# Graph attention on one core: the last four row blocks of the matrix loaded through spare buffers, three of them during the first slots

## The chip, the cores and the metric

The kernel runs on one core of a Trainium2 chip. The metric is the device time of one execution in microseconds; the time before is 324.26 us, the median of three runs (324.1 to 325.0). All lines below are those of the kernel before.

## What is computed

x is 2048 x 128, adj is 2048 x 2048 (sparse, positive, with a full diagonal), W is 128 x 128 and a has 256 entries. With h = relu(layernorm(x)):

```
XW = h @ W
s_col, s_row = XW @ a[:128], XW @ a[128:]
den = exp(leaky_relu(s_row[:, None] + s_col[None, :], 0.01))
att = den / (adj @ den)
out = x + adj @ (att @ XW)
```

## The kernel before, in words

**The trick.** exp(leaky_relu(.)) has two branches, and which one holds for a pair depends only on the sum of two scores. The kernel sorts the 2048 columns by their score and deals the nodes, in the order of their own scores, into 32 slots of 126 nodes, each of which belongs to one of 16 blocks of 128 sorted columns. Then adj @ den becomes, for each block, one or more matmuls over the few nodes whose branch changes inside the block (a *slot*, weights `den_now`), and a running sum over whole blocks (the *carries*: two rows a slot, added to the table that the slots gather from).

**Buffers.** `big` holds the transposed adjacency, 16 column tiles of 2048; `ring` is four rows of 8 KB a partition, first the landing place of row blocks 8 to 11 and then, as eight half slots, that of the gathers; `table` holds XW with two score columns; `row_bc`, `reg_w`, `reg_sq` and `reg_n` are rows of 8 KB that are used for one thing after another. `adj_t` in DRAM holds the transposed adjacency, one tensor for each half of 1024 columns, with 32 further rows for the carries.

**Stages.** (1) Up to about 48 us: the sync engine issues the loads of x, W, a and row blocks 0 to 11 of adj (`load_row`, L268; blocks 0 to 7 into the right half of `big`, 8 to 11 into `ring`). TensorE makes XW and turns each row block with 16 transposes (`turn_adj`, L435), four banks at a time; ScalarE copies each bank into `big` (`copy_turned`, L686). Between the turns TensorE counts ranks from comparisons by VectorE (`count_later`, L516; `COUNTS_AFTER`). ScalarE makes the exponentials of the scores after the copy of block `EXPS_AFTER` (L731 to L734). (2) To about 78 us: ranks become sort matrices and slot numbers, mostly on VectorE in one long chain; TensorE makes the carries of the first half (L570), sorts, and spreads results. When the first eight blocks are turned, the sync engine stores the first half of the transposed adjacency to `adj_t` in eight pieces of 1 MB (L287 to L289), then loads row blocks 12 to 15 (L290) into those columns of `big` that their transposes will take, 512 B at a time. ScalarE copies the carries out of their bank and issues their store (`store_carries`, L744). (3) From 78 us: 64 slots, 32 for each half (`slots`, L606: two matmuls of 512 columns each); VectorE adds the result into `big` (`add`, L1017), later makes att (`scale`, `att`) with ScalarE's reciprocal (`inverse`, L775), TensorE multiplies att with the sorted XW (`product`, L621), and at the end with adj (`final`, L636).

**What sets the order around the change.** Each engine's order is written out by hand and semaphores join them. On the sync queue (L261 on): loads, first-half stores, rows 12 to 15, the score line (`s_line`, L294), the sorted weights' line and its broadcast (L296 to L300), the store of XW (L302), the broadcast of the score line into `row_bc` (L304), and from L306 the stores of the second half, each behind a count of slots. GpSimd issues a gather for each slot, eight ahead (`gather`, L383); the first waits for three things:

```python
            pool.wait_ge(idx_ok, 1)
            pool.wait_ge(carry_stored[0], 16)
            pool.wait_ge(adj_t_stored[0], 16 * PIECES)
```

TensorE turns block 12 at L587, between sort and slot scores (L591, which first waits for the copy of the carries, L588, as they share bank 0), block 13 at L603 ahead of slot 0, blocks 14 and 15 behind slots 0 and 1 (`H1_TURN`, L74). The carries of the second half need all 16 blocks; they follow in pairs of tiles behind slots 3 to 10 (`H1_CARRIES`, L76). Slot 0 (L606) needs the first gather, its weights (`den`, L756, on ScalarE) and two copies of spread weights (`copy_w`, L752). `keep_warm` (L439) is a filler of TensorE on zeros.

Of the kernel before, what the change touches and what calls it, by code (L numbers as in the profile page):

```python
# [17 lines left out]
BF16 = mybir.dt.bfloat16  # L18
# [3 lines left out]
P = 128  # L22
# [12 lines left out]
def build_gnn(nc, x, adj, w, a, out):  # L35
# [3 lines left out]
    T = N // P  # L39
# [15 lines left out]
                    11: (11, 12, 13, 14, 15)}  # L55
    EXPS_AFTER = 9
    RING = 4
# [15 lines left out]

    H1_TURN = {0: T - 2, 1: T - 1}  # L74
    ROW_EXP_AT = 13
    H1_CARRIES = {3 + k: (2 * k, 2 * k + 1) for k in range(T // 2)}  # L76
    H1_CARRIES_AT = 11

# [23 lines left out]
    with ExitStack() as ctx:  # L102
# [24 lines left out]
        def half_of(h, t, first=0, n=H):  # L127
# [8 lines left out]
            "p (t k n) -> p t k n", k=WSORT, n=S)  # L136
        pick_row = row_bc[:, N // 4:3 * N // 4].bitcast(BF16).rearrange("p (t r) -> p t r", r=P)
        w_bc = reg_w
# [67 lines left out]
        w_line = reg_n[0:T, N - P:N]  # L206
        s_line = row_bc[0:T, 0:P]
        in_step = den_now[:, 0:2, :].rearrange("p a b -> p (a b)").bitcast(BF16).rearrange("p (a b) -> p a b", b=S)
# [15 lines left out]
        PAD = T // 2  # L224
        carry_sb = [den_now[:, 6:8, :].rearrange("p a b -> p (a b)"), reg_sq[:, 0:Q]]
        att_sum = row_bc[:, :].rearrange("p (t f) -> p t f", f=P)
# [35 lines left out]
        def _(sp):  # L262
# [5 lines left out]
            def load_row(r):  # L268
                rows = adj[r * P:(r + 1) * P, :]
                if r < T // 2:  # L270
                    sp.dma_start(big[:, 2 * r:2 * r + 2, H:N], rows.rearrange("p (t i) -> p t i", t=2)).then_inc(
                        ld_wide[r], 16)
                elif r < T - RING:
                    sp.dma_start(ring[:, r % RING, 0:N], rows).then_inc(ld_adj[r % RING], 16)
                else:
                    sp.dma_start(big[:, :, r * P:(r + 1) * P], rows.rearrange("p (t k) -> p t k", k=P)).then_inc(
                        ld_late[r % RING], 16)

            for r in range(T - RING):
                load_row(r)  # L280

# [6 lines left out]
            for k in range(PIECES):  # L288
                store_piece(0, k)  # L289
            for r in range(T - RING, T):  # L290
                load_row(r)

            sp.wait_ge(s_line_ok, 1)
# [6 lines left out]
            sp.dma_start(w_bc[:, N // 2:N], w_line_dram[:, N // 2:N].broadcast_to((P, N // 2))).then_inc(w_loaded, 16)  # L300
            sp.wait_ge(xw_sb, XW_BANKS)
            sp.dma_start(xw_dram.rearrange("(t p) f -> p t f", p=P), table[:, :, 0:FO]).then_inc(xw_stored, 16)  # L302
            sp.wait_ge(s_stored, 16)
            sp.dma_start(row_bc[:, :], s_line_dram.broadcast_to((P, N))).then_inc(row_loaded, 16)  # L304

            sp.wait_ge(adj_sb, T * C)  # L306
            for k in range(PIECES):
                sp.wait_ge(num_done, (3 * k + 4) * HC)
                store_piece(1, k)
# [20 lines left out]
        def _(pool):  # L330
# [52 lines left out]
            def gather(g):  # L383
                h, s, k = g // S, g % S, g % HALF_RING
                if g >= HALF_RING:

                    pool.wait_ge(num_done, (g - HALF_RING + 1) * HC)
                else:

                    pool.wait_ge(adj_turned, (T - 2 * RING + k // 2 + 1) * C)  # L390
                if g == S:
                    pool.wait_ge(carry_stored[1], 16)
                    pool.wait_ge(adj_t_stored[1], 16 * PIECES)
                nc.gpsimd.indirect_dma_start(  # L394
                    out=half_slots[k], out_offset=None, in_=adj_t[h],
                    in_offset=bass.IndirectOffsetOnAxis(ap=slot_idx[:, s:s + 1], axis=0),
                    bounds_check=N + 2 * T - 1, oob_is_err=False).then_inc(gathered[k], 16)
# [4 lines left out]
            for g in range(STEPS):  # L402
                gather(g)
                if g == XW_AT:
                    pool.wait_ge(xw_stored, 16)
                    pool.wait_ge(node_sorted_ok, 1)
                if g >= XW_AT and g % 2 == 0 and g < XW_AT + 2 * T:
                    gather_xw((g - XW_AT) // 2)

        @block.tensor  # L410
        def _(pe):
            def turn_group(r, g):
# [11 lines left out]
                for k in range(G):  # L424
                    t = g * G + k
                    if r < T // 2:
                        tile = half_of(1, 2 * r + t // (T // 2), t % (T // 2) * P, P)
                    elif r < T - RING:
                        tile = ring[:, r % RING, t * P:(t + 1) * P]
                    else:  # L430
                        tile = big[:, t, r * P:(r + 1) * P]
                    last = nc.tensor.transpose(ps[:, C + g, k * P:(k + 1) * P], tile, ident[:])  # L432
                last.then_inc(adj_turned, 1)

            def turn_adj(r):  # L435
                for g in range(C):
                    turn_group(r, g)
# [100 lines left out]

            keep_warm(2, 7)
            pe.wait_ge(bound_in_ok, 1)  # L540
            nc.tensor.matmul(ps[:, 1, 0:T], ones[:], bound_in, start=True, stop=True).then_inc(bound_done, 1)
            keep_warm(2, 8)

# [42 lines left out]
            nc.tensor.transpose(ps[0:T, 1, P:2 * P], w_sorted[:], ident[:]).then_inc(w_line_turned, 1)  # L586
            turn_adj(T - 4)  # L587
            pe.wait_ge(carry_sb_ok, 1)  # L588
# [13 lines left out]
            spread(w_sorted, 1, 2, w_bc_done)  # L602
            turn_adj(T - 3)  # L603
            pe.wait_ge(w_line_ok, 1)
# [78 lines left out]
        def _(act):  # L683
# [18 lines left out]
            copy_turned(0)  # L702
            act.wait_ge(xw_sb, XW_BANKS)
            copy_turned(1)
            act.wait_ge(tri_ok, 9)
# [24 lines left out]

            for r in range(4, T - RING):  # L731
                copy_turned(r)
                if r == EXPS_AFTER:
                    exponentials()  # L734
# [9 lines left out]
            def store_carries(h, bank):  # L744
                act.wait_ge(carry_done, h + 1)
                nc.scalar.copy(carry_sb[h], ps[:, bank, 0:Q]).then_inc(carry_sb_ok, 1)
                act.wait_ge(carry_sb_ok, h + 1)
# [40 lines left out]
            copy_w(0, 2)  # L788
            copy_turned(T - 4)
            act.wait_ge(slot_s_ok, 1)  # L790
# [7 lines left out]
            for g in range(2, G):  # L798
                den(g)
            copy_turned(T - 3)  # L800
            for g in range(G, DEN_LEAD):
# [3 lines left out]
            for g in range(STEPS):  # L805
# [6 lines left out]
                if g == H1_CARRIES_AT:  # L812
                    store_carries(1, 6)
                if g == T - 1:
                    act.wait_ge(carry_stored[1], 16)
                if g >= XW_LEAD and (g - XW_LEAD) % 2 == 0 and g < XW_LEAD + 2 * T:
# [6 lines left out]
        def _(dve):  # L823
# [148 lines left out]
            V.tensor_tensor(pick_node[:, :, 0:S], in_step, by_tile(tile_skip[:], S), ALU.mult).then_inc(pick_ok, 1)  # L972
            V.tensor_scalar(pick_node[:, :, S:2 * S], in_step, prow[:], None, ALU.mult).then_inc(pick_ok, 1)
            V.tensor_tensor(pick_row, by_tile(place, P), by_block(iota_row, T), ALU.is_equal).then_inc(pick_ok, 1)
            dve.wait_ge(sorted_done, 1)
# [127 lines left out]
```

## Time and profile before

| what | value |
|---|---|
| median of the runs | 324.26 us |
| the profiled execution's own time | 325.61 us |
| its span in the trace | 323.8 us |
| TensorE matmul busy | 306.2 us (95%) |
| VectorE, ScalarE, GpSimd busy | 219.3, 185.4, 104.7 us |
| mean granted TensorE clock | 0.989 |
| DMA | 75.22 MB, mean 232 GB/s |

The span is counted from the first to the last instruction, and the 1.8 us around it belong to start and end. The profiled execution is 1.35 us slower than the median. Busy shares are means over stages that have different limits: the first 78 us hold the loads and the sort, the rest is a stream of matmuls.

### The profile page before, as it was taken

Reading aid. Unit: us, or ns where it says so; the run is one execution under the profiler, and the core shown is the slowest. Engines: PE = TensorE matmul, PEld = TensorE weight load, DVE = VectorE, ACT = ScalarE, POOL = GpSimd, SP = SyncE. Lnnn points to the kernel's source line nnn. Section 1 sums busy time; section 2 is a strip of 40 time slices with the busy share of each in tenths; the row PEclk is TensorE's granted clock in tenths of the full one; section 3 lists DMA queues with packets and bytes.
Section 4 is the critical chain, followed back from the end, with each engine's and each line's share of the span. In section 5 each row is a group of like instructions: output and inputs, shape, how many; then the busy total and the mean of one; then the engine's idle time right before and its main releaser. Section 6 shows DMA issues by size and latency. Waiting matters only on the chain.

```text
span 323.8 us, 6184 instructions
## 1 busy us (share of the span) xinstructions
PE 306.2 (95%) x2235; PEld 223.2 (69%) x2237; DVE 219.3 (68%) x326; ACT 185.4 (57%) x286; POOL 104.7 (32%) x111
## 2 busy tenths in 40 slices
PE   8999978773999998999999999999999999999996
PEld 4899965571633432566666666467777779999996
DVE  5779989950353469999999983799999887010101
ACT  1639987253621166999999951179999776000000
POOL 2010012237246567855888633435400000000000
PEclk9999999996999999999999999999999999999999
DMA  8999899999999757439989985100343366430112
GB/s 252 409 408 420 331 400 404 310 303 378 393 413 367 256 198 271 165 118 358 318 305 321 371 275 184 35 10 17 120 133 130 128 186 211 142 120 0 34 35 64
DMA packets 29611, 75.22 MB, mean 232 GB/s; under 512 B 6506, under 2 KB 13068, under 8 KB 28428
## 3 DMA queue, kind: packets, MB, share of 16 engines
q1 hardware_dynamic: 19588, 56.19, 47.7%
q0 software_dynamic: 9728, 18.37, 16.5%
q8 instruction: 18, 0.29, 0.4%
q10 hardware_dynamic: 264, 0.26, 0.2%
q14 instruction: 13, 0.11, 0.1%
HBM read 71.89 MB, written 19.15 MB: 281 GB/s over the span
## 4 chain that ended last, share of the span: by engine, by line
PE 87%; DMA 5%; DVE 4%; ACT 2%; issue 1%; DVEq 0%; POOLq 0%; ACTq 0%
PE ps L618 33%; PE ps L650 18%; PE ps L630 18%; PE ps L432 6%; PE ps L561 5%; DMA ring<-adj_t,slot_idx 2%; DMA adj_t<-den_now 2%; PE ps L449 2%; DVE big L1025 2%; ACT big L690 1%; PE ps L503 1%; PE ps L496 1%; PE ps L442 1%; PE ps L520 1%; PE ps L476 1%
## 5 line engine op out<-in xcount | busy, mean ns | idle before, releaser
L618 PE MATMUL ps<-ring,den_now 128*128 128x512 f32 x256 | 121.4, 606 | 8.1 <-DMA ring<-adj_t,slot_idx 6.2
L1025 DVE SCALAR_TENSOR_TENSOR big<-big,goes_on,ps 128x1024 f32 x64 | 81.7, 1277 | 45.1 <-PE ps L618 44.6
L394 POOL DMA_INDIRECT ring<-adj_t,slot_idx x64 | 76.6, 1197 | 71.1 <-PE ps L618 44.6
L618 PEld LDWEIGHTS ps<-ring,den_now 128*128 128x128 f32 x256 | 44.9, 192 | 55.4 <-issue 52.7
L630 PEld LDWEIGHTS ps<-table,big 128*128 128x128 f32 x512 | 61.7, 192 | 12.9 <-issue 12.7
L630 PE MATMUL ps<-table,big 128*128 128x128 f32 x512 | 62.2, 275 | 0.0
L650 PEld LDWEIGHTS ps<-row_bc,big 128*128 128x128 f32 x512 | 59.3, 192 | 2.9 <-issue 2.9
L650 PE MATMUL ps<-row_bc,big 128*128 128x128 f32 x512 | 60.6, 275 | 0.0
L768 ACT ACTIVATE den_now<-reg_w,slot_np,slot_gp 128x128 f32 x64 | 30.5, 487 | 27.9 <-PE ps L618 21.9
L782 ACT ACTIVATE reg_sq<-big 128x1024 f32<-128x1024 f32 x32 | 33.5, 1048 | 17.2 <-DVE big L1025 12.2
L1036 DVE SCALAR_TENSOR_TENSOR reg_n<-row_bc,w_inv,big 128x1024 f32<-128x1024 f32 x32 | 41.0, 1283 | 1.6
L690 ACT COPY big<-ps 128x512 f32<-128x512 f32 x64 | 32.7, 605 | 14.9 <-PE ps L432 13.1
L1044 DVE TENSOR_TENSOR big<-reg_n,reg_sq 128x1024 f32<-128x1024 f32 x32 | 39.0, 1218 | 1.0 <-ACT reg_sq L786 1.0
L784 ACT ACTIVATE reg_sq<-reg_sq,eps_col 128x1024 f32<-128x1024 f32 x32 | 36.8, 1151 | 1.0
L786 ACT ACTIVATE reg_sq<-reg_sq 128x1024 f32<-128x1024 f32 x32 | 33.9, 1059 | 1.0
L432 PE MATMUL ps<-ident,big 128*128 128x128 f32 x192 | 23.5, 277 | 1.6 <-DMA big<-in_adj 1.6
L1080 DVE TENSOR_TENSOR ring<-ps,ring 128x512 f32<-128x512 f32 (+1 forms) x5 | 2.9, 585 | 32.5 <-PE ps L650 32.5
L432 PEld LDWEIGHTS ps<-ident,big 128*128 128x128 f32 x192 | 21.5, 142 | 4.0 <-DMA big<-in_adj 1.9
L379 POOL DMA_INDIRECT table<-xw_dram,node_sorted x16 | 19.6, 1225 | 7.5 <-PE ps L618 3.8
L561 PE MATMUL ps<-big,reg_n 128*32 128x256 f32 x256 | 15.7, 382 | 0.0
L561 PEld LDWEIGHTS ps<-big,reg_n 128*32 128x32 f32 x256 | 7.8, 109 | 9.6 <-issue 6.1
L901 DVE TENSOR_SCALAR_CACHE_REDUCE reg_w<-reg_n,c_nat 128x1920 bf16<-128x1920 f32 (+7 forms) x8 | 10.7, 1341 | 0.0
(185 smaller groups left out, 171.2 us busy)
## 6 DMA issues: line engine op xcount, KB each, us to landing
adj_t<-big SPq DMA_DIRECT2D x16, 1024.0 KB, 11.7
big<-adj_t SPq DMA_DIRECT2D x32, 512.0 KB, 4.8
big<-in_adj SPq DMA_DIRECT2D x12, 1024.0 KB, 13.7
ring<-in_adj SPq DMA_DIRECT2D x4, 1024.0 KB, 19.3
reg_w<-in_x SPq DMA_DIRECT2D x2, 512.0 KB, 4.6
ring<-adj_t,slot_idx POOLq DMA_INDIRECT x64, 5.5
xw_dram<-table SPq DMA_DIRECT2D x1, 1024.0 KB, 14.9
row_bc<-s_line_dram SPq DMA_DIRECT2D x1, 1024.0 KB, 17.7
```

The source lines that it names most:

```text
L394: nc.gpsimd.indirect_dma_start(out=half_slots[k], out_offset=None, in_=adj_t[h], in_offset=bass.IndirectOffsetOnAxis(ap=slot_idx[:, s:s + ...
L432: last = nc.tensor.transpose(ps[:, C + g, k * P:(k + 1) * P], tile, ident[:])
L561: last = nc.tensor.matmul(ps[q * 2 * T:(q + 1) * 2 * T, bank, 0:Q], carry_w[:, t, :], half_of(h, t, q * Q, Q), start=(t == 0), stop=(t == ...
L618: nc.tensor.matmul(ps[:, b + c, :], den_now[:, k, :], half_slots[k][:, c * CH:(c + 1) * CH], start=True, stop=True).then_inc(num_done, 1)
L630: last = nc.tensor.matmul(ps[:, C + h * HC + k // G, k % G * P:(k % G + 1) * P], half_of(h, J, k * P, P), table[:, J, 0:FO], start=(J == 0 ...
L650: last = nc.tensor.matmul(ps[:, bank, j * P:(j + 1) * P], half_of(i // (T // 2), t, i % (T // 2) * P, P), att_sum[:, t, :], start=(t == 0 ...
L690: nc.scalar.copy(big[:, g * G:(g + 1) * G, r * P:(r + 1) * P], ps[:, C + g, :].rearrange("p (k i) -> p k i", k=G)).then_inc(adj_sb, 1)
L784: nc.scalar.activation(sq, sq, ACT.Ln, bias=eps_col[:, 1:2]).then_inc(logged, 1)
L786: nc.scalar.activation(sq, sq, ACT.Exp, scale=-1.0).then_inc(recip_ok, 1)
L1025: V.scalar_tensor_tensor(out=part, in0=part, scalar=goes_on[:, s:s + 1], in1=ps[:, b:b + HC, :].rearrange("p b n -> p (b n)"), op0=ALU.mul ...
L1036: V.scalar_tensor_tensor(out=scaled[e % 2], in0=row_bc[:, h * H:(h + 1) * H], scalar=w_inv[:, J:J + 1], in1=half_of(h, J), op0=ALU.max, op ...
L1044: V.tensor_tensor(half_of(h, J), scaled[e % 2], squares[e % 2], ALU.mult).then_inc(att_ok, 1)
```

## The change

`late_rows` gives the four last row blocks whole rows of 8 KB a partition as landing places: block 12 and 15 in `table`, 13 in `row_bc`, 14 in `reg_sq`. Block 12 is loaded ahead of the stores of the first half, behind a wait until XW is stored and its score columns are copied; XW's store moves from the sync queue to ScalarE, behind the last copy of XW. Blocks 13 to 15 are loaded when the first matmul of slot 0 is done, and are turned behind slots 4, 5 and 6. Block 12 is turned where seven fillers stood. The score line moves from `row_bc` to `den_now`, so the copy of the first carries waits for its store; its broadcast waits until all blocks are turned. The exponentials come after block 11 instead of 9; the carries of the second half behind slots 7 to 14; its stores after slots 8, 10, ..., 22 instead of 4, 7, ..., 25. GpSimd's gather for the eighth half slot waits for the slot scores, whose matrix `pick_row` now lies there, and its first gather of XW for the last turn.

```diff
@@ -53,7 +53,7 @@
...
                     11: (11, 12, 13, 14, 15)}
-    EXPS_AFTER = 9
+    EXPS_AFTER = 11
     RING = 4
@@ -71,10 +71,10 @@
...
-    H1_TURN = {0: T - 2, 1: T - 1}
+    H1_TURN = {4: T - 3, 5: T - 2, 6: T - 1}
     ROW_EXP_AT = 13
-    H1_CARRIES = {3 + k: (2 * k, 2 * k + 1) for k in range(T // 2)}
-    H1_CARRIES_AT = 11
+    H1_CARRIES = {7 + k: (2 * k, 2 * k + 1) for k in range(T // 2)}
+    H1_CARRIES_AT = 15
@@ -134,7 +134,9 @@
...
             "p (t k n) -> p t k n", k=WSORT, n=S)
-        pick_row = row_bc[:, N // 4:3 * N // 4].bitcast(BF16).rearrange("p (t r) -> p t r", r=P)
+        late_rows = [table.rearrange("p t f -> p (t f)")[:, 0:N], row_bc[:, :], reg_sq[:, :],
+                     table.rearrange("p t f -> p (t f)")[:, 0:N]]
+        pick_row = half_slots[HALF_RING - 1].bitcast(BF16).rearrange("p (t r) -> p t r", r=P)
         w_bc = reg_w
@@ -204,7 +206,7 @@
...
         w_line = reg_n[0:T, N - P:N]
-        s_line = row_bc[0:T, 0:P]
+        s_line = den_now[0:T, 7, :]
         in_step = den_now[:, 0:2, :].rearrange("p a b -> p (a b)").bitcast(BF16).rearrange("p (a b) -> p a b", b=S)
@@ -222,7 +224,7 @@
...
         PAD = T // 2
-        carry_sb = [den_now[:, 6:8, :].rearrange("p a b -> p (a b)"), reg_sq[:, 0:Q]]
+        carry_sb = [den_now[:, 6:8, :].rearrange("p a b -> p (a b)"), table.rearrange("p t f -> p (t f)")[:, T * FA - Q:T * FA]]
         att_sum = row_bc[:, :].rearrange("p (t f) -> p t f", f=P)
@@ -273,10 +275,13 @@
...
                 else:
-                    sp.dma_start(big[:, :, r * P:(r + 1) * P], rows.rearrange("p (t k) -> p t k", k=P)).then_inc(
-                        ld_late[r % RING], 16)
+                    sp.dma_start(late_rows[r % RING], rows).then_inc(ld_late[r % RING], 16)
             for r in range(T - RING):
+                load_row(r)
+            sp.wait_ge(xw_stored, 16)
+            sp.wait_ge(nat_ok, 2)
+            for r in range(T - RING, T - 3):
                 load_row(r)
@@ -287,9 +292,6 @@
...
                 store_piece(0, k)
-            for r in range(T - RING, T):
-                load_row(r)
-
             sp.wait_ge(s_line_ok, 1)
@@ -298,14 +300,16 @@
...
             sp.dma_start(w_bc[:, N // 2:N], w_line_dram[:, N // 2:N].broadcast_to((P, N // 2))).then_inc(w_loaded, 16)
-            sp.wait_ge(xw_sb, XW_BANKS)
-            sp.dma_start(xw_dram.rearrange("(t p) f -> p t f", p=P), table[:, :, 0:FO]).then_inc(xw_stored, 16)
+            sp.wait_ge(num_done, 1)
+            for r in range(T - 3, T):
+                load_row(r)
             sp.wait_ge(s_stored, 16)
+            sp.wait_ge(adj_turned, T * C)
             sp.dma_start(row_bc[:, :], s_line_dram.broadcast_to((P, N))).then_inc(row_loaded, 16)
...
             for k in range(PIECES):
-                sp.wait_ge(num_done, (3 * k + 4) * HC)
+                sp.wait_ge(num_done, (2 * k + 8) * HC)
                 store_piece(1, k)
@@ -388,6 +392,8 @@
...
                     pool.wait_ge(adj_turned, (T - 2 * RING + k // 2 + 1) * C)
+                if g == HALF_RING - 1:
+                    pool.wait_ge(pick_s_done, 1)
                 if g == S:
@@ -403,6 +409,7 @@
...
                     pool.wait_ge(xw_stored, 16)
+                    pool.wait_ge(adj_turned, T * C)
                     pool.wait_ge(node_sorted_ok, 1)
@@ -428,7 +435,7 @@
...
                     else:
-                        tile = big[:, t, r * P:(r + 1) * P]
+                        tile = late_rows[r % RING][:, t * P:(t + 1) * P]
                     last = nc.tensor.transpose(ps[:, C + g, k * P:(k + 1) * P], tile, ident[:])
@@ -536,10 +543,11 @@
...
-            keep_warm(2, 7)
+            turn_adj(T - 4)
+            pe.wait_ge(shift_ok, 2)
             pe.wait_ge(bound_in_ok, 1)
             nc.tensor.matmul(ps[:, 1, 0:T], ones[:], bound_in, start=True, stop=True).then_inc(bound_done, 1)
-            keep_warm(2, 8)
+            keep_warm(2, 6)
@@ -584,7 +592,6 @@
...
             nc.tensor.transpose(ps[0:T, 1, P:2 * P], w_sorted[:], ident[:]).then_inc(w_line_turned, 1)
-            turn_adj(T - 4)
             pe.wait_ge(carry_sb_ok, 1)
@@ -600,7 +607,6 @@
...
             spread(w_sorted, 1, 2, w_bc_done)
-            turn_adj(T - 3)
             pe.wait_ge(w_line_ok, 1)
@@ -701,6 +707,7 @@
...
             act.wait_ge(xw_sb, XW_BANKS)
+            act.dma_start(xw_dram.rearrange("(t p) f -> p t f", p=P), table[:, :, 0:FO]).then_inc(xw_stored, 16)
             copy_turned(1)
@@ -728,7 +735,7 @@
...
-            for r in range(4, T - RING):
+            for r in range(4, T - 3):
                 copy_turned(r)
@@ -743,6 +750,8 @@
...
                 act.wait_ge(carry_done, h + 1)
+                if h == 0:
+                    act.wait_ge(s_stored, 16)
                 nc.scalar.copy(carry_sb[h], ps[:, bank, 0:Q]).then_inc(carry_sb_ok, 1)
@@ -786,7 +795,6 @@
...
             copy_w(0, 2)
-            copy_turned(T - 4)
             act.wait_ge(slot_s_ok, 1)
@@ -797,7 +805,6 @@
...
                 den(g)
-            copy_turned(T - 3)
             for g in range(G, DEN_LEAD):
@@ -811,8 +818,6 @@
...
                     store_carries(1, 6)
-                if g == T - 1:
-                    act.wait_ge(carry_stored[1], 16)
                 if g >= XW_LEAD and (g - XW_LEAD) % 2 == 0 and g < XW_LEAD + 2 * T:
@@ -971,6 +976,7 @@
...
             V.tensor_scalar(pick_node[:, :, S:2 * S], in_step, prow[:], None, ALU.mult).then_inc(pick_ok, 1)
+            dve.wait_ge(adj_turned, (T - RING) * C)
             V.tensor_tensor(pick_row, by_tile(place, P), by_block(iota_row, T), ALU.is_equal).then_inc(pick_ok, 1)
```

## Rows read from the trace of the kernel before

**Rows 1.** Chain of waits: start us, us, what ended the wait
```profile
61.23 7.55 DMA adj_t<-den_now
...
69.72 7.89 DMA ring<-adj_t,slot_idx
...
77.75 3.75 PE ps L618 x4
...
83.54 1.72 PE ps L618 x4
...
85.25 1.75 PE ps L432 x16
...
93.35 1.00 PE ps L561 x16
```

**Rows 2.** Timeline of TensorE (PE), 62 to 92 us: start, us, line, operation
```profile
67.20 0.84 PE L591 MATMUL ps<-reg_sq,row_bc 128*128 128x96 bf16 x16
...
69.66 1.91 PE L432 MATMUL ps<-ident,big 128*128 128x128 f32 x16
...
77.75 3.75 PE L618 MATMUL ps<-ring,den_now 128*128 128x512 f32 x4 [6.18 <-DMA ring<-adj_t,slot_idx]
```

**Rows 3.** Stretches: us, busy us by engine, then PEclk, DMA share, GB/s
```profile
36.00:38.00 2.00, 2.00 (x38) 1.99 (x37) 2.00 (x7) 1.69 (x5) 0.00 (x0) 1.00 0.27 104
...
38.00:48.00 10.00, 8.03 (x111) 7.54 (x111) 8.46 (x35) 9.55 (x23) 1.22 (x5) 1.00 1.02 398
...
68.00:74.00 6.00, 3.57 (x57) 3.33 (x54) 1.47 (x8) 3.88 (x11) 3.37 (x4) 1.00 0.96 287
...
74.00:79.00 5.00, 1.25 (x2) 0.77 (x3) 0.00 (x0) 1.70 (x4) 3.84 (x4) 0.61 1.02 392
...
88.50:89.50 1.00, 1.00 (x4) 0.46 (x3) 0.56 (x1) 0.64 (x2) 0.01 (x1) 1.00 1.13 348
```

**Rows 4.** Timeline of the sync queue (SPq, time of issuing), 30 to 100 us
```profile
37.08 8.72 SPq L284 DMA_DIRECT2D adj_t<-big  x8
45.84 23.29 SPq L276 DMA_DIRECT2D big<-in_adj  x4
```

**Rows 5.** DMA issues from 45.3 to 45.8: KB each, us to landing
```profile
adj_t<-big SPq DMA_DIRECT2D x1, 1024.0 KB, 16.2
```

**Rows 6.** Timeline of ScalarE (ACT), 18 to 20, 71.5 to 72.2, 112 to 113.2 us
```profile
18.50 1.07 ACT L690 COPY big<-ps 128x512 f32<-128x512 f32 x2 [1.61 <-DVE table L878]
...
71.60 0.56 ACT L754 COPY reg_w<-ps 128x512 f32<-128x512 f32 x1
...
112.31 1.03 ACTq L748 DMA_DIRECT2D adj_t<-reg_sq  x1
```

**Rows 7.** DMA queues from 84 to 85: packets, MB, share of 16 engines
```profile
q0 software_dynamic: 97, 0.34, 84.6%
q1 hardware_dynamic: 96, 0.05, 16.2%
```

**Rows 8.** DMA issues from 37 to 37.3: KB each, us to landing
```profile
adj_t<-big SPq DMA_DIRECT2D x1, 1024.0 KB, 4.1
```

**Rows 9.** DMA queues from 117 to 117.5: packets, MB, share of 16 engines
```profile
q10 hardware_dynamic: 3, 0.00, 1.3%
```

**Rows 10.** DMA issues of the whole run: KB each, median us to landing
```profile
row_bc<-s_line_dram SPq DMA_DIRECT2D x1, 1024.0 KB, 17.7
...
out<-ring SPq DMA_DIRECT2D x2, 128.0 KB, 1.8
```

**Rows 11.** DMA queues from 115 to 116: packets, MB, share of 16 engines
```profile
q10 hardware_dynamic: 65, 0.07, 19.4%
```

**Rows 12.** DMA issues from 127.9 to 128.2: us to landing
```profile
ring<-adj_t,slot_idx POOLq DMA_INDIRECT x1, 3.7
```

**Rows 13.** DMA issues from 131.4 to 131.7: us to landing
```profile
ring<-adj_t,slot_idx POOLq DMA_INDIRECT x1, 2.6
```

**Rows 14.** Timeline of TensorE, 40 to 48 us
```profile
44.85 2.03 PE L432 MATMUL ps<-ident,ring 128*128 128x128 f32 x16 [1.67 <-ACT big L690]
```

## The prediction

> **What bounds the kernel now.** I read the chain of waits first. From about 84 us on it is almost wholly TensorE: slot matmuls, turns, products. So what the change is worth is decided by when slot 0 starts and by what TensorE has to do or wait for after it. Slot 0 starts at 77.75, released by the first gather; that gather was issued at 69.72, released by the carry store, which was issued at 61.23 and took 7.55 us to land [rows 1]. This stretch, from the end of the carries to slot 0, is the bubble that the change is after. TensorE idles 6.18 us ahead of slot 0 and then runs it at the low clock (granted 0.61 on average in 74 to 79): 3.75 us instead of 1.72 [rows 1 to 3].
>
> Why are the two transfers slow? The table of stretches shows the DMA at 398 GB/s from 38 to 48, and full, but at only 287, from 68 to 74 [rows 3]. The sync queue shows what fills it: eight stores of the first half from 37.08, the last of them issued at about 45.4, then the four late row loads, whose issue drags on until 69.1 [rows 4]. The last store lands 16.2 us after its issue, at 61.6 [rows 5]. The first gather therefore waits for the carry store, not for the stores, and both share the engines with rows 12 to 15.
>
> **Part 1: row 12 and the score table's spill go ahead of the stores.** The store of XW (1.05 MB) leaves the sync queue and is issued by ScalarE behind its last copy, just ahead of row 1's copies at 18.50 [rows 6], into the stream of row loads. In 88.5 to 89.5, where its packets have the engines almost to themselves, they move at 348 GB/s [rows 3], so it takes 3.0 us of DMA time. The loads of the first 12 rows end at about 36.2, where the rate falls to 104 GB/s [rows 3]; now loads and XW end at 39.2. Row 12 may be issued only when XW is stored, because it lands in the same table.
>
> Is XW through early or last? In 84 to 85, XW's small packets and the gather's large ones come in equal numbers, 96 and 97, XW having 16.2% of the time [rows 7]. XW has 128 packets on each engine; the rows from 22 to 36 us (14 us at 25 GB/s an engine, in packets of 4 and 8 KB) have under 60, so I take XW to be last: through at 39.2. The first store after the idle stretch landed 4.1 us after issue for 2.6 us of data (1.05 MB at 400 GB/s) [rows 8], so 0.7 us go ahead of the data and 0.8 behind. XW stored: 40.0; row 12's data from 40.7 to 43.3 (2.6 us). The stores follow in the queue: before, 23.8 us passed between their first data (37.8) and the last landing (61.6). They now land at 67.1, 5.5 us later than before. Bounds: 1.5 us less if XW slips through early, so that no gap opens; another 1.5 us less if the tail of the stores shortens with no late rows behind it.
>
> **Part 2: the carry store now stands behind the stores.** The score line moves to the buffer that the carries are copied into, so ScalarE waits for its store before the copy. That store is queued behind the eight stores on the sync queue, so it lands with them, at 67.1. What was beside the stores (carry store landed at 68.8, stores at 61.6) is now behind them in a row. Behind this wait on ScalarE stand the copy, the carry store, the first weight copy and the slot exponentials; on TensorE the slot scores wait for the copy, as it frees their bank.
>
> The copy and its issue take 0.6. For the carry store in a quiet stretch there is one row: issued at 112.31 [rows 6], its last three packets pass after 117.0 [rows 9], so 5.2 us. The bounds are 1.8 us, the landing of an output store of the same 128 KB [rows 10], and 7.55 under load. I take 5.2, as it is the same access pattern. It moves on few engines: in 115 to 116 it had 19.4% of the 16 [rows 11]. The Trainium skill says why that may stay so (DMA: Bandwidth & Descriptors, "Why a DMA increments its semaphore by 16 and not by 1"): the number of engines must divide the slowest dimension of both sides; here that is 4, and 19.4% of 16 is 3.1, which agrees.
>
> So the carry is stored at 67.1 + 0.6 + 5.2 = 72.9. GpSimd needs 0.9 from landing to gather (68.8 to 69.72): 73.8. The gather itself took 7.89 us under load; later ones took 3.7 and 2.6 [rows 12, 13]. I take 3.2, the mean, since nothing else is then queued: slot 0 at 77.1 with 0.1 for the start. The other inputs of slot 0 come sooner: before, from the slot scores (67.20) to the end of the last weight copy (72.16) it took 5.0 us [rows 2, 6]; now from 67.9 and 1.6 us longer, as the issue and the first weight copy stand ahead on ScalarE: 74.5. Slot 0 gains 0.65 us. TensorE again idles for several us, so I leave slot 0 at the low clock, as before.
>
> **Part 3: three turns behind slot 0 instead of two.** Row 13 was turned at 69.66 to 71.5, in the shadow of the gather [rows 2]. Now its 16 transposes stand after slot 4, on the path: +1.8 us, the time of such a turn on the chain at 85.25 (1.75) [rows 1]. Turns of 14 and 15 and the eight carries are only moved: 0.
>
> Do the rows come in time? They are issued when the first matmul of slot 0 is done, about 79. Three are 3.15 MB. If packets alternate one to one as in [rows 7], and the rows' (8 KB) are twice a gather's (4 KB), they get two thirds of 392 GB/s [rows 3]: 12.0 us, plus 0.7 to 3 for the start and 0.8 to land: 92.5 to 94.8. TensorE is through slot 6 and two turns at 77.1 + 2.0 (low clock) + 7 x 1.72 + 2 x 1.8 = 94.7. They just fit; 0.2 for it. GpSimd's wait for the last turn at gather 10 holds back gathers 11 and on; slot 11 is four slots and their carries away, 4 x (1.72 + 1.00) = 10.9 us, and a gather took 7.9 at its slowest [rows 1]: 0. The broadcast of the scores goes out at about 97 and is needed by DVE at slot 16, over 20 us later; it took 17.7 us under load [rows 10]: 0.
>
> **Part 4: what has cover.** Moving the exponentials behind row 11 removes TensorE's stall of 1.67 us at 44.85 [rows 14], but the chain that it speeds up now ends in a wait for the stores: 0, and the 1.67 us would be gained only if the stores came first. Row 12's turn replaces the fillers: 0, as it lands at about 44.1 (issue plus 4.1) and is due behind row 11's turn, which now ends at 45. The stores of the second half start four slots later and come every two slots instead of three, so they end three slots sooner; the gathers that share the engines with them run 8 slots ahead: 0, and if that lead is used up, slots wait for gathers.
>
> **Sum:** -0.65 + 1.8 + 0.2 = +1.35 us on the profiled execution (325.61, 1.35 above the median); on the median 324.26 + 1.35 = 325.6.
>
> **Rivals.**
> - XW slips in early and no gap opens: slot 0 is 1.5 us sooner, sum -0.15: 324.1. For it: ScalarE's DMAs are a queue of their own (q10) [rows 11]. Against: the equal packet counts. Under 0.3% (1.0 us, about what a measurement of this kernel can tell from no change).
> - Faster: the carry store is quick once queues are empty. Its place is the 5.2 us, its price up to 3.4. At 1.8 and a gather of 2.6, the weight copies bind instead and slot 0 starts at 74.5; with half of the shorter tail 73.8: -3.95 + 2.0, about -2: 322.3. It decides as soon as the carry store takes under 3 us. For it: the 128 KB output store; against: the store at 112.31. The Trainium skill (DMA: Bandwidth & Descriptors, "Anatomy of one DMA") puts a transfer at about 2.0 us and its bytes over 436 GB/s, an estimate of 2.3 us here, with which the sum would be -1.55; no row of this pattern shows it.
> - Slower by more: the rows get only half of the DMA. Then three take 15.7 us and TensorE waits some 3 us at the third turn: +4.4, 328.6. For it: the first gathers keep their queue full at 392 GB/s in 74 to 79 [rows 3].
>
> **How the numbers follow.** Forecast 0.38 (slower 0.25, same 0.13, since its terms are good to 1 us); XW early 0.20 (same 0.14, faster 0.06); quick carry 0.26 (faster 0.24, same 0.02); late rows 0.14 (slower). The rest, 0.02, is split over same and slower. Faster 0.30, same 0.30, slower 0.40. The range goes from just under the quick carry (322.3, with the full tail 321.6) to late rows, 328.6.
>
> **What would show it.** Right: XW's landing after 38, the last store's near 67, the score line with it, the carry copy directly after, slot 0 near 77, three turns of 1.8 us between slots 4 and 7 with little idle time. Wrong: a carry store landing in 2 us, a slot 0 before 75.5 or after 79, or turns that wait for their rows for more than 1 us.

## The result, and the profile after

The changed kernel takes 330.27 us (median of 4 runs, 329.98 to 330.57) against 324.27 for the kernel before beside it (4 runs, 324.1 to 325.0): the ratio is 1.0181, 95% interval 1.0162 to 1.0199. It is slower by 6.0 us where 1.35 was forecast, and the time lies above the range. The profiled execution took 330.57 (span 328.7), 4.96 above the one before; the other 1.0 is that the execution profiled before stands 1.35 above its median, this one 0.3. Two executions of kernels further down ran in a slower state, over 1.5% above the fastest of their kernel, and are left out of all medians and ratios.

The chain of waits of the changed kernel, 36 to 100 us (start, us, what ended the wait), answers to [rows 1]:

```profile
52.07 16.56 DMA s_line_dram<-den_now
...
68.70 0.38 ACT den_now L755
...
69.11 3.33 DMA adj_t<-den_now
...
73.37 6.62 DMA ring<-adj_t,slot_idx
...
80.13 12.00 PE ps L624 x20
92.13 1.75 PE ps L439 x16
...
95.59 1.75 PE ps L439 x16
```

Ahead of the carry store a new row has come in: the score line's own store, issued at 52.07 behind the eight stores and landed at 68.63. The carry store that follows is quick (3.33), the first gather isn't (6.62), and slot 0 starts at 80.13 instead of 77.75. Then five slots take 12.00 us; at full clock they take 8.6 (5 x 1.72).

The stretches (us, busy time by engine, then PEclk, DMA share, GB/s; two single us stand among them) answer to [rows 3]:

```profile
36.00:38.00 2.00, 2.00 (x28) 1.99 (x27) 2.00 (x7) 1.80 (x4) 0.00 (x0) 1.00 1.00 382
38.00:40.00 2.00, 2.00 (x33) 1.99 (x32) 2.00 (x7) 2.00 (x5) 0.00 (x0) 1.00 0.73 235
40.00:42.00 2.00, 2.00 (x30) 1.99 (x29) 2.00 (x9) 1.84 (x5) 0.00 (x0) 1.00 0.15 50
42.00:44.00 2.00, 2.00 (x28) 1.99 (x27) 2.00 (x11) 1.94 (x6) 0.00 (x0) 1.00 0.85 225
44.00:46.00 2.00, 0.55 (x8) 0.28 (x6) 1.83 (x11) 1.92 (x6) 0.00 (x0) 1.00 0.81 213
46.00:48.00 2.00, 0.32 (x3) 0.32 (x4) 1.86 (x6) 1.02 (x5) 1.03 (x4) 1.00 0.96 363
48.00:62.00 14.00, 13.48 (x201) 9.30 (x200) 10.26 (x32) 8.94 (x21) 3.78 (x6) 0.88 1.02 417
68.00:74.00 6.00, 3.88 (x56) 3.70 (x56) 1.47 (x8) 2.14 (x6) 0.63 (x1) 0.62 0.09 26
73.00:74.00 1.00, 0.02 (x1) 0.00 (x0) 0.00 (x0) 0.74 (x2) 0.63 (x1) 1.00 0.04 8
74.00:80.00 6.00, 0.00 (x0) 0.00 (x0) 0.00 (x0) 3.52 (x8) 4.61 (x5) 0.66 0.78 260
76.00:77.00 1.00, 0.00 (x0) 0.00 (x0) 0.00 (x0) 0.71 (x2) 0.77 (x1) 0.50 0.83 221
80.00:86.00 6.00, 5.87 (x7) 2.52 (x8) 1.28 (x1) 0.49 (x1) 3.96 (x4) 0.50 1.03 419
86.00:92.00 6.00, 6.00 (x15) 2.29 (x14) 3.84 (x3) 0.49 (x1) 1.98 (x2) 0.98 1.02 420
```

Two holes are to be seen. From 38 to 48 the DMA, which was full there before, is slack. Against the 417 GB/s of 48 to 62, these ten us move some 2.0 MB less, 4.8 us of transfer. From 68 to 74 nearly nothing moves (26 GB/s), since everything waits for one small store. TensorE's clock falls twice to 0.50, its lower level of 1.2 GHz: from 65.7 to 72.5, after it has idled since 63.7, and, after a stretch at 1.00, from 76.0 to 86.2, through the idle time ahead of slot 0 and more than the first slot.

The sync queue's timeline (time of issuing) answers to [rows 4] and shows the order that makes the holes:

```profile
40.95 0.33 SPq L278 DMA_DIRECT2D table<-in_adj  x1
41.32 10.71 SPq L289 DMA_DIRECT2D adj_t<-big  x8
52.07 2.21 SPq L296 DMA_DIRECT2D s_line_dram<-den_now  x1
72.56 0.32 SPq L299 DMA_DIRECT2D w_line_dram<-reg_n  x1
73.97 0.34 SPq L302 DMA_DIRECT2D reg_w<-w_line_dram  x1
82.21 0.36 SPq L278 DMA_DIRECT2D row_bc<-in_adj  x1
```

Row 12 can't go before 40.95, when XW's store has landed, and the eight stores stand behind it. The load of the weights' second half (line 302) goes out at 73.97, 0.6 us behind the first gather. Why XW is so late: it was issued at 17.33, and its landing came 23.6 us after that. The row of ScalarE's timeline, and under it the queues' table of 22 to 36 us (packets, MB, share of 16 engines):

```profile
17.33 0.41 ACTq L710 DMA_DIRECT2D xw_dram<-table  x1
```

```profile
q1 hardware_dynamic: 958, 5.33, 91.2%
q10 hardware_dynamic: 959, 0.49, 11.6%
```

The row loads (q1) and XW (q10) get as many packets each, as in [rows 7], but a packet of XW holds about a tenth of the bytes. The Trainium skill (DMA: Bandwidth & Descriptors, "Queues, rings and completion order") says that an engine goes round the queues that have work and takes a packet from each in turn; the equal counts agree.

An account on the span (+4.9): slot 0 starts 2.4 later; from its start to the end of slot 14 with the same eight carries it takes 43.8 us (80.13 to 123.93) instead of 41.0 (77.75 to 118.7), of which 1.75 is the third turn and 1.1 more time at the low clock; from there to 136.55 (before: 131.66) 0.3 less. The last 192.1 us are the same in both.

### The profile page after: what moved, and what is told of

The parts are those of the page before. It is cut to its first block, busy times and chain, and to the rows that moved or that the text cites. A ratio compares the mean times of both kernels' runs of the same rounds, so it can differ in the third digit from the quotient of the medians.

```text
span 328.7 us, 6169 instructions
## 1 busy us (share of the span) xinstructions
PE 306.4 (93%) x2226; PEld 224.1 (68%) x2228; DVE 218.7 (67%) x326; ACT 186.2 (57%) x286; POOL 105.7 (32%) x111
## 4 chain that ended last, share of the span: by engine, by line
PE 84%; DMA 8%; SPq 3%; DVE 2%; issue 1%; ACT 0%; DVEq 0%; POOLq 0%; ACTq 0%
PE ps L624 33%; PE ps L656 17%; PE ps L636 17%; PE ps L439 7%; DMA s_line_dram<-den_now 5%; SPq L289 3%; PE ps L569 2%; DMA ring<-adj_t,slot_idx 2%; DVE big L1031 2%; PE ps L456 1%; PE ps L510 1%; PE ps L503 1%; PE ps L449 1%; DMA adj_t<-den_now 1%; PE ps L527 1%
## 5 line engine op out<-in xcount | busy, mean ns | idle before, releaser
L624 PEld LDWEIGHTS ps<-ring,den_now 128*128 128x128 f32 x256 | 45.6, 195 | 56.9 <-issue 53.5
L383 POOL DMA_INDIRECT table<-xw_dram,node_sorted x16 | 21.1, 1320 | 15.8 <-issue 14.9
L569 PE MATMUL ps<-big,reg_n 128*32 128x256 f32 x256 | 15.7, 382 | 0.0
L439 PE MATMUL ps<-ident,big 128*128 128x128 f32 x128 | 15.5, 275 | 0.0
L439 PEld LDWEIGHTS ps<-ident,big 128*128 128x128 f32 x128 | 13.9, 140 | 0.6 <-DMA big<-in_adj 0.4
## 6 DMA issues: line engine op xcount, KB each, us to landing
table<-in_adj SPq DMA_DIRECT2D x2, 1024.0 KB, 10.6
xw_dram<-table ACTq DMA_DIRECT2D x1, 1024.0 KB, 23.6
```

What stands on the lines that cost most here:

```text
L624: nc.tensor.matmul(ps[:, b + c, :], den_now[:, k, :], half_slots[k][:, c * CH:(c + 1) * CH], start=True, stop=True).then_inc(num_done, 1)
```

## The experiments

Each kernel ran beside the kernel before on the same chip. That one had medians of 324.9 to 325.2 beside the experiments, 0.6 to 0.9 more than beside the changed kernel, so differences from the changed kernel are given by the medians, and by the ratios gains are 0.4 to 1.1 larger. The edits are to the changed kernel unless another is named.

| kernel | us, median | ratio to before, 95% |
|---|---|---|
| changed kernel | 330.27 | 1.0181 (1.0162 to 1.0199) |
| row 12 in another buffer | 324.7 | 0.9987 (0.9957 to 1.0016) |
| carries in a free place | 326.52 | 1.0041 (1.0007 to 1.0075) |
| both | 322.65 | 0.9920 (0.9898 to 0.9942) |
| fillers ahead of slot 0 | 330.08 | 1.0140 (1.0116 to 1.0164) |
| weights behind slot 0 | 331.22 | 1.0192 (1.0150 to 1.0234) |
| both, turns a slot later | 328.06 | 1.0092 (1.0058 to 1.0126) |
| both, rows on the gather | 326.89 | 1.0064 (1.0041 to 1.0087) |
| both, rows earlier still | 325.75 | 1.0032 (1.0012 to 1.0052) |
| before, exponentials moved | 322.49 | 0.9911 (0.9878 to 0.9943) |
| before, XW early | 325.54 | 1.0009 (0.9988 to 1.0030) |
| changed, exponentials back | 330.11 | 1.0165 (1.0134 to 1.0197) |
| both, exponentials back | 323.19 | 0.9944 (0.9925 to 0.9963) |

**Row 12 without the wait for XW.** Row 12 lands in row_bc, so that it needn't wait; the wait moves to rows 13 to 15.

```
-        late_rows = [table..., row_bc[:, :], reg_sq[:, :], table...]
+        late_rows = [row_bc[:, :], table..., reg_sq[:, :], row_bc[:, :]]
...
-            sp.wait_ge(xw_stored, 16)
             sp.wait_ge(nat_ok, 2)
...
             sp.wait_ge(num_done, 1)
+            sp.wait_ge(xw_stored, 16)
```

> Edit: row 12 lands in row_bc and row 13 in table, so row 12 no longer waits for XW's store. Theory (slot 0 is the end of one line: XW stored at 40.9, row 12, eight stores, score line at 68.6, carry store, gather): the DMA's hole from 38 to 46 closes, the score line lands 3 to 4 us sooner (near 65), slot 0 starts near 76.7 and the time falls by 3 to 4 us, to 326.3 to 327.3. Rival (the DMA is full up to 66 in any case, XW and row 12 add 2 MB, and the hole costs little): the last store moves by under 1 us and the time by under 1 us.

324.7: more comes back than expected. The stretches and the chain of this kernel:

```profile
40.00:42.00 2.00, 2.00 (x34) 1.99 (x33) 2.00 (x9) 1.84 (x4) 0.00 (x0) 1.00 1.03 388
42.00:44.00 2.00, 2.00 (x31) 1.99 (x30) 2.00 (x9) 1.94 (x5) 0.00 (x0) 1.00 1.04 409
```

```profile
47.70 15.87 DMA s_line_dram<-den_now
...
64.05 3.33 DMA adj_t<-den_now
```

The hole is gone, the score line lands at 63.57, 5.1 us sooner than 68.63, and the carry store starts 5.1 sooner. So the hole of 38 to 48 is worth about 5.6 us (330.27 less 324.7), and it comes from row 12's wait for XW, which also holds the eight stores behind it in the queue. Slot 0 even starts 7.3 sooner, at 72.80: the weights' load goes out 1.3 us behind the first gather here, and the gather takes 4.4 us instead of 6.62. Part of that is lost again, as the low clock then holds for 9.0 us behind its start instead of 6.1; the third turn starts at 93.67, 5.4 sooner.

**The carries in a free place.** They are copied to slots 2 and 3 of den_now instead of 6 and 7, so ScalarE needn't wait for the score line's store; the users of these slots wait instead.

```
-        carry_sb = [den_now[:, 6:8, :]..., ...]
+        carry_sb = [den_now[:, 2:4, :]..., ...]
...
-                if h == 0:
-                    act.wait_ge(s_stored, 16)
...
-                if g == HALF_RING - 2:
+                if g == 2:
                     act.wait_ge(carry_stored[0], 16)
+                if g == HALF_RING - 1:
+                    act.wait_ge(s_stored, 16)
```

> Edit: the first carries are copied to another buffer, so their copy no longer waits for the score line's store. Theory: the carry store goes beside the stores again, the first gather is released by the last store's landing (near 68.6 plus 0.9) instead of 73.4, slot 0 starts near 76 and the time falls by about 4 us, to 326. Rival (beside the stores the carry store takes 7.5 us or more and queues behind them; the gather's own latency decides): the carry lands no sooner than 70 and the time falls by under 2 us.

326.52. The chain of this kernel:

```profile
61.25 7.50 DMA adj_t<-den_now
...
69.69 6.48 DMA ring<-adj_t,slot_idx
...
76.30 11.87 PE ps L624 x20
```

The same store takes 7.50 beside the stores and 3.33 behind them, but it starts 7.9 us sooner, and slot 0 gains 3.8. The wait put in for the reuse of the buffer costs about 3.8 us in all, good to about 1 us, as the executions of this kernel go from 324.5 to 329.2.

**Both edits.** (This kernel is called e3 in what was expected of a later one.)

> Edit: both of the two before. Theory: their gains add, as they are two links of one line: slot 0 near 72.5, the time falls by 7 to 8 us to about 323, under the kernel before the change. Rival (slot 0 is then held by the weight copies or by the sorted line): the gain stops at 4 to 5 us, near 326.

322.65: 2.2 below the kernel before, 7.6 below the changed one; less than the two gains added (5.6 and 3.8). At slot 0 they nearly add: it starts 10.2 us sooner than in the changed kernel, held now by a weight copy, as the rival has it, but without the rival's price; the loss comes behind it, where turns wait for rows. Its timeline of TensorE:

```profile
69.96 9.26 PE L624 MATMUL ps<-ring,den_now 128*128 128x512 f32 x16 [1.48 <-ACT reg_w L761]
79.60 1.95 PE L624 MATMUL ps<-ring,den_now 128*128 128x512 f32 x4 [0.37 <-DMA ring<-adj_t,slot_idx]
83.20 1.97 PE L439 MATMUL ps<-ident,table 128*128 128x128 f32 x16 [1.65 <-DMA table<-in_adj]
```

Slot 0 starts 7.8 us sooner than in the kernel before, and the span is only 3.1 shorter (320.7 against 323.8; 2.2 by the medians). 1.75 go to the third turn and 2.6 to waits: 0.37 and 1.65 in these rows, 0.24 and 0.3 at the turns that follow. The other 0.4 was not followed up.

**The first gather and the low clock, one by one.** First 24 products of the identity ahead of slot 0, to hold the clock:

```
+            pe.wait_ge(adj_sb, (T - 3) * C)
+            for _ in range(24):
+                nc.tensor.matmul(ps[:, C + 1, 0:P], ident[:], ident[:], start=True, stop=True)
```

> Edit: 24 matmuls of 128 columns on TensorE (6.6 us) in the idle stretch ahead of slot 0. Theory: TensorE stays at the high clock, slots 0 to 4 take 8.6 us instead of 12.0, and the time falls by about 3.3 us to 327. Rival (the low clock gives rows 13 to 15 and the gathers the time that they need): the turns and slots then wait for them and the time falls by under 1 us.

Then the load of the weights' second half behind slot 0 instead of right behind the first gather:

```
+            sp.wait_ge(num_done, 1)
             sp.dma_start(w_bc[:, N // 2:N], ...).then_inc(w_loaded, 16)
-            sp.wait_ge(num_done, 1)
```

> Edit: the load of the second half of the sorted weights (512 KB), issued 0.6 us after the first gather in the changed kernel, is put behind the first matmul of slot 0. Theory (that load takes the engines ahead of the first gather: 6.5 to 7.1 us where it follows the gather by 0.6 us, 4.4 to 4.5 where it comes later): the first gather lands in 4.5 instead of 6.6 us, slot 0 starts near 78.0; rows 13 to 15 land about 1.5 us behind the load, which the low clock covers; the time falls by 1 to 2 us from 330.3. Rival (the first gather is slow by itself): its landing stays at 6 us or more and the time moves by under 0.5 us.

TensorE in the kernel with fillers, and in the one with the late weights, under it the first gather of the latter in its chain of waits:

```profile
80.49 9.09 PE L627 MATMUL ps<-ring,den_now 128*128 128x512 f32 x20 [2.10 <-DMA ring<-adj_t,slot_idx]
...
98.48 1.97 PE L439 MATMUL ps<-ident,table 128*128 128x128 f32 x16 [1.46 <-DMA table<-in_adj]
```

```profile
78.07 11.93 PE L624 MATMUL ps<-ring,den_now 128*128 128x512 f32 x20 [4.53 <-DMA ring<-adj_t,slot_idx]
91.53 1.97 PE L439 MATMUL ps<-ident,row_bc 128*128 128x128 f32 x16 [1.53 <-DMA row_bc<-in_adj]
...
99.05 1.97 PE L439 MATMUL ps<-ident,table 128*128 128x128 f32 x16
```

```profile
73.56 4.38 DMA ring<-adj_t,slot_idx
```

Both steps do what was meant. The five slots take 9.09 instead of 12.00; the first gather takes 4.38 instead of 6.62 and slot 0 starts 2.1 sooner. Neither gives much time (by the medians 0.2 less and 0.95 more, by the ratios 1.3 less and 0.4 more), as the third turn starts at 98.48 and 99.05 (99.06 in the changed kernel): the turns wait for rows 13 to 15, the last of which lands 15.9 and 17.2 us after its issue. This is a floor that the changed kernel hides: its rows come just before they are used (the third is issued at 83.08, takes 14.6, and is turned at 99.06). With rows landing as they do there, at 97.7, a TensorE that is sooner can gain 1.4 us at most. And the load taken away from the gather now runs beside the rows, so the kernel with late weights shows what that load costs the gather, not what a quick gather would be worth by itself.

**Can the floor be moved?** Three edits to the kernel with both repairs. The turns a slot later, after slots 5 to 7, with what follows them:

```
-    H1_TURN = {4: T - 3, 5: T - 2, 6: T - 1}
+    H1_TURN = {5: T - 3, 6: T - 2, 7: T - 1}
```

> Edit: both links cut as in e3, and the turns of rows 13 to 15 one slot later (after slots 5 to 7, carries after 8 to 15). Theory (in e3 the three turns waited 2.2 us for their rows): the waits shrink to under 0.7 us and the time falls by 1.5 to 2 us from 322.65, to about 321. Rival (the gathers, which share the engines with the rows, hold the slots instead): slots 5 and 6 wait and the time stays within 0.7 us of 322.65.

The rows released by the first gather, and ahead of the weights' load:

```
+            sp.wait_ge(gathered[0], 16)
+            sp.wait_ge(xw_stored, 16)
+            for r in range(T - 3, T):
+                load_row(r)
             sp.wait_ge(w_stored, 16)
...
-            sp.wait_ge(num_done, 1)
-            sp.wait_ge(xw_stored, 16)
-            for r in range(T - 3, T):
-                load_row(r)
```

> The kernel of 322.65 with the loads of rows 13 to 15 released by the first gather instead of by slot 0, and set ahead of the load of the second half of the weights: issued at about 70 instead of 72.0 to 73.1. Theory (the rows' arrival bounds slots 4 to 6, whose turns wait 1.65, 0.24 and 0.3 there): they land some 2 us earlier and the waits go, 320.5 to 321.3. Rival 1 (the DMA engines are full from 74 on, so rows and gathers only change places): slots wait for their gathers instead, 322.2 to 323.0. Rival 2 (the weights land behind 3 MB, ScalarE stands at the weights of slot 8 with the copies of the turns behind it): 324 or more.

And earlier still, with pick_s_done in place of gathered[0]:

> As the kernel before this one, the loads of rows 13 to 15 released already when the last product that reads their buffers is done: issued at about 68, 4 us earlier than in the kernel of 322.65, beside the first gathers. Theory (DMA engines moved only 10 to 310 GB/s between 64 and 74 there, so there is room for about 1 MB more): all waits of the turns go, slots 1 to 4 wait at most 0.5 in all for their gathers: 320.3 to 321.2. Rival 1 (the first gather, 4.5 there, is slowed by the rows as it was by the weights' load, to 6 or more): 322.5 to 324.0. Rival 2 (weights late, ScalarE held): 324 or more.

All three are slower than 322.65, each by another wait. The timeline of GpSimd with the turns a slot later; the waits of ScalarE (us in total, times, longest) with the rows on the gather; and TensorE with the rows earlier still:

```profile
78.83 0.99 POOL L400 DMA_INDIRECT ring<-adj_t,slot_idx  x1 [0.30 <-issue]
95.65 0.97 POOL L383 DMA_INDIRECT table<-xw_dram,node_sorted  x1 [15.84 <-issue]
```

```profile
ACT den_now L777 <- DMA reg_w<-w_line_dram: 17.4, 1, 17.4
```

```profile
74.77 3.14 PE L624 MATMUL ps<-ring,den_now 128*128 128x512 f32 x4 [2.23 <-DMA ring<-adj_t,slot_idx]
78.49 5.70 PE L624 MATMUL ps<-ring,den_now 128*128 128x512 f32 x8 [0.58 <-issue]
85.08 1.96 PE L624 MATMUL ps<-ring,den_now 128*128 128x512 f32 x4 [0.89 <-DMA ring<-adj_t,slot_idx]
```

With the turns later, GpSimd stands 15.84 us at its wait for the last turn (done at 94.9), and the gathers behind it are late: TensorE waits 2.26 at 105.71. That slots 4 and 5 waited 1.12 and 1.82 as well leaves its share in the 5.4 us open. With the rows on the gather, the weights take 17.1 us instead of 8.0, ScalarE stands at the weights of slot 8 until 89.2, and the second turn waits 2.81 for the copies of the first: rival 2, with slots 3 and 4 waiting 0.65 and 1.77 as well. With the rows earlier still no turn waits, and slots 1 to 4 wait for gathers 3.7 us instead, while the clock falls again from 75.4 to 82.2: neither the theory nor the first rival's place, as it is not the first gather (4.4) but the next ones that are slowed (the third takes 10.1). The weights are late there too (15.4), and the time is rival 2's, but TensorE doesn't wait for ScalarE. From 74 to 91 the DMA in the kernel with both repairs moves 404 GB/s on average. So the three rows and the gathers of that stretch share one full resource; in these three edits another order only changed who waits.

**The exponentials.** In the kernel before, the exponentials alone are moved behind copy 11, and TensorE's next use of their bank waits for them:

```
-    EXPS_AFTER = 9
+    EXPS_AFTER = 11
...
+            pe.wait_ge(shift_ok, 2)
             pe.wait_ge(bound_in_ok, 1)
```

> Edit, on the kernel before the change: the exponentials after block 11 instead of 9 (with the wait that the change adds for it), nothing else. Theory (what the sort chain gains is covered by the carry store and the late rows in the queue): the time stays within 1 us of 324.3. Rival (the chain sets the end of the carries and so the first gather): the stall of 1.67 us goes, the carry store goes out 1.4 us sooner, and the time falls by 1.4 us.

322.49, 2.7 below the kernel before beside it (325.17): the theory fails, and the rival's 1.4 is too little. The carry store starts at 58.85 instead of 61.23 and slot 0 at 74.23 instead of 77.75. Then EXPS_AFTER is put back to 9 in the changed kernel, and in the one with both repairs:

> The changed kernel with one part undone: the exponentials back behind copy 9. Theory (the part is worth 2.7 in the kernel before, but hidden in the changed one): TensorE waits 2.75 for row 12 until 47.68 whatever ScalarE does, the stores start after copy 7, and the score line is held by SP's queue until 52.07, so the stall of 1.67 that comes back falls into the wait for row 12: 330.3, within 0.7. Rival (the part shortens the changed kernel's path too): the stall of 1.67 to 2.4 comes back on the path, 332.0 to 333.0.

> The kernel with row 12 in row_bc and a free place for the carries (322.65), the exponentials back behind copy 9. There row 12 is in time (its turn at 45.44 waits for nothing), so theory: the stall comes back on TensorE's path ahead of the carries and their store starts 1.7 to 2.4 later, 324.3 to 325.1. Rival (VectorE's counts, which end the chain there until 45, set the time): no change, 322.4 to 323.0.

330.11 and 323.19. TensorE in the changed kernel with the exponentials back:

```profile
43.77 2.03 PE L439 MATMUL ps<-ident,ring 128*128 128x128 f32 x16 [1.67 <-ACT big L696]
...
47.48 1.97 PE L439 MATMUL ps<-ident,table 128*128 128x128 f32 x16 [0.95 <-DMA table<-in_adj]
...
79.95 10.60 PE L624 MATMUL ps<-ring,den_now 128*128 128x512 f32 x20 [6.94 <-DMA ring<-adj_t,slot_idx]
...
97.38 1.97 PE L439 MATMUL ps<-ident,table 128*128 128x128 f32 x16
```

The stall of [rows 14] is back, and it shortens the wait for row 12 from 2.75 to 0.95: no change, the theory. (The profiled execution is the fastest of its five, 329.13: its five slots take 10.60 instead of 12.00, and the third turn starts as its row lands.) With both repairs it costs 0.5 us by the medians and 0.8 by the ratios, whose intervals overlap; that is less than the 1.7 to 2.4 of the theory. Its slot 0 is 0.5 later, and the turns then wait 1.36 instead of 1.65. The gain of this part seems to need a kernel in which neither the score line nor the rows hold what comes next.

**XW early alone,** in the kernel before (its store moved from the sync queue to ScalarE, as the change does):

> Edit, on the kernel before the change: XW's store alone is moved to ScalarE, ahead of row 1's copies; nothing waits for it before the first gather of XW. Theory (it only adds 3 us of DMA time ahead of the stores, and lands last): XW lands near 40 or later, the stores and the late rows end some 3 us later, the first gather waits behind them and the time grows by 1 to 3 us. Rival (the hole of 2 us between loads and stores takes it in, and the first gathers find an emptier queue): the time stays within 1 us or falls.

325.54, no change: the rival, not the theory. XW lands 29.9 us after its issue, and nothing waits for it. Early XW costs nothing by itself; it costs where something waits for it.

## Why the prediction was wrong, by its steps

- **XW last, row 12 behind it (part 1):** right in kind and nearly in size. XW was stored at 40.9 (forecast 40.0), last of its neighbours; the rival of an early XW fell by the equal packet counts. Row 12's load, though, shared the DMA with the stores that were just starting, while all of it together moved 213 to 225 GB/s, and landed at 47.6 instead of 44.1. The score line landed at 68.63 instead of 67.1: **+1.5**. TensorE did wait 2.75 for row 12, which the sum had at 0; this was hidden, since the score line came later still.
- **The carry store behind the stores (part 2):** right that it now stands in a row with them. 3.33 us instead of 5.2: **-1.9**. The Trainium skill (DMA: Bandwidth & Descriptors, "Anatomy of one DMA"), which states its rule for DMAs that GpSimd issues, while ScalarE issues this one, gave an estimate of 2.3; the row lies between that and the value taken. In 70.5 to 71.5 the store's queue had 25.5% of 16 engines, 4.1, with which the rule on four engines (the Trainium skill, same page, "Why a DMA increments its semaphore by 16 and not by 1") agrees.
- **The first gather (part 2), the step that failed most:** "I take 3.2, the mean, since nothing else is then queued". It took 6.62: **+3.4**. The weights' load had been left out of the queue's reading; in the changed kernel it goes out 0.6 us behind the gather. With that load moved away the gather takes 4.38; the other 1.2 over 3.2 are not explained by a run. 1.5 - 1.9 + 3.4 is the 3.0 by which slot 0 was late (80.13, forecast 77.1).
- **The low clock for slot 0 alone (part 2):** it held for 6.1 us of slots, until 86.2, where before it held for 4.2, from 77.75 to 82.0. Five slots took 12.00 where 2.0 + 5 x 1.72 = 10.6 was counted: **+1.4**. The step "as before" took over how long the low clock had lasted in the one row. The idle time doesn't tell: TensorE idled 5.46 ahead of 69.13 and 7.11 ahead of slot 0, but with the exponentials back it idled 6.14 and 6.94 there and the five slots took 10.60, and with row 12 in another buffer it idled only 4.14 ahead of slot 0 and the low clock held for 9.0 us behind it. What decides it stays open.
- **The third turn and the rows (part 3):** 1.75 for the turn (1.8), and no wait for rows (0.2). The third turn began at 99.06, forecast 94.9: 4.2 late, which is 3.0 + 1.4 - 0.2. "They just fit" held, but slot 0 itself releases the rows, so the last of them lands 17.6 us behind its start, and 18.0 to 20.9 with fillers, late weights or both repairs; this is why mending the gather or the clock alone gives so little. The late rows rival named the right wait, unseen in the changed kernel and deciding in the repaired ones. (Its 15.7 us for three rows is reckoned at 400 GB/s; at the 392 of its row it is 16.0.)
- **What has cover (part 4):** the exponentials at 0: right for the changed kernel. In the kernel before they alone are worth 2.7, which the prediction did not say; put onto that kernel (322.49), the rest of the change loses 7.8 by the medians.
- **The sum:** 1.35 + 4.2 = 5.55 against 4.96 measured on the profiled executions. Of the 0.6 between them, 0.3 is a turn that ran at the low clock before (2.04) and doesn't now, 0.3 lies after slot 14.

The chances named slower as likeliest, but the range stopped where one rival stopped, 328.6: the misses of gather and clock were both outside the terms that got bounds. The gather had two ends in the text, 7.89 and 2.6, and only the low one was carried into the range; with 7.89 it would have reached 330.

## What to carry to other kernels

Before a transfer is moved to another queue, look for what the new order makes wait for it: an early store of small packets beside loads of large ones is the last to land, which costs nothing until a load needs its buffer. Reusing a buffer that is still being stored turns two transfers that ran side by side into a row; a free place for 128 KB was worth 3.8 us. And where a mended wait gives nothing, look for the transfers that it releases: work that slot 0 sets off can't come sooner than slot 0 plus its own transfer time over a full DMA.

## What was not expected of the hardware

- A load that is issued 0.6 us behind a gather delays it from 4.4 to 6.6 us, although the gather was first; issued 1.3 us behind it, with row 12 in another buffer, the same load left it at 4.4.
- Where a load starts beside stores, in 42 to 46, the DMA moved only 213 to 225 GB/s at a share of 0.81 to 0.85, whereas the stores that follow, in 48 to 62, had 417 at 1.02. What slows the engines there was not separated.
- The same 128 KB store took 3.33 us in a quiet stretch and 7.50 under load, and 1 MB of XW 23.6 us behind equal packet counts, 33.1 when more rows followed.
